# Retention sums in column tiles of the attention sums' bank, and retention scores copied by ScalarE and masked by GpSimd

### What does this kernel compute?

```python
xn = layernorm(x)
# branch 1: retention, 16 heads, key width 8, value width 16
qr, kr = rotary(xn @ Wq + bq), rotary((xn @ Wk + bk) * 8 ** -0.5)
mask = where(i >= j, exp(decay_h * (i - j)), 0);  mask = mask / sqrt(mask.sum(-1))
qk = (qr @ kr.T) * mask
qk = qk / clip(abs(qk.sum(-1)), 1)
o = group_norm(qk @ v)                       # over the 16 values of a head
s = (silu(xn @ Wg + bg) * o) @ Wo + bo
# branch 2: a transformer layer, 16 heads of width 8, 8 experts (top 2) and a shared one
X = xn + softmax(q @ k.T * 8 ** -0.5) @ v @ wo
moe = shared_swiglu(h2) + sum(combine_e * ((silu(h2 @ gate_e) * (h2 @ up_e)) @ down_e))
out = x + s * silu(X + moe)
```

### What does the change do?

- The decays move into the rotary tables: q carries exp(decay (i+1)), k its inverse, and the mask is one triangle of ones for all heads. The decayed q (qd) serves scores and states alike.
- The value weights and biases are centred over each head once at the start, so the group mean need not be subtracted.
- A retention sum is now computed transposed (17 values x 128 tokens), chunk c in column tile c, into the bank of the attention sums, whose weights are widened by 17 zero columns. The state's part is accumulated there too. One ScalarE copy and four transposes carry both kinds of sums.
- ScalarE copies the retention scores out of PSUM, and GpSimd multiplies them with the triangle.

```diff
-            def earlier_chunks(b):
...
-                    mm(bankof(use)[:, 0:H * DV1], qd[:, c, :], state[:, c - 1, :]).then_inc(*full(use))
...
+            def ret_sums(b, h, joined):
+                g, m = divmod(h, HG)
+                pe.wait_ge(*masked.count(b, h + 1))
...
+                def part(c):
+                    return bankof(f"OU{g}")[SLOT * c:SLOT * c + DV1, m * P:(m + 1) * P]
...
                 for c in range(NT):
-                    ins_ = mm(bankof(use)[:, c * w:(c + 1) * w], rsc[:, h % 2, c * P:(c + 1) * P], vr[:, c, h, :])
-                ins_.then_inc(*full(use))
+                    ins_ = mm(part(c), vr[:, c, h, :], rsc[:, h % 2, c * P:(c + 1) * P],
+                              start=(m == 0 and not joined), stop=(c == 0), skip_group_check=True)
+                for c in range(1, NT):
+                    ins_ = mm(part(c), state[:, c - 1, h * DV1:(h + 1) * DV1], qd[:, c * P:(c + 1) * P],
+                              start=False, stop=True, skip_group_check=True)
+                if m == HG - 1:
+                    ins_.then_inc(*full(f"OU{g}"))
...
# TensorE, in a step
                     if C:
                         gate(c, u)
+                    if (A or Bs) and j == 1 and g:
+                        sums_transposed(i, g - 1, A)
                     if A and n:
-                        ret_sums(i, n - 1)
+                        ret_sums(i, n - 1, Bs)
...
-                    if Bs and j == 1 and g:
-                        att_out(b, g - 1)
...
# ScalarE
+            def ret_copy(b, h):
+                use = f"rs{h}"
+                a.wait_ge(*bank_full(use, b))
+                a.copy(rsc[:, h % 2, :], bankof(use)).then_inc(*read(use))
+
+            def retention_sums(i, g, joined):
...
+                o = bankof(f"T{g}").rearrange("p (m c w) -> p c m w", m=HG, w=SLOT)
+                heads = slice(g * HG, (g + 1) * HG)
+                a.copy(Uv[:, :, heads, :], o[:, :, :, 0:DV])
+                a.activation(Us[:, :, heads], o[:, :, :, DV], ACT.Square).then_inc(*read(f"T{g}"))
...
# VectorE: its ret_mask, ret_add and group_means are gone
...
# GpSimd
+            def ret_mask(b, h):
+                cs = "p (c s) -> p c s"
+                scores = rsc[:, h % 2, :].rearrange(cs, c=NT)
+                p.wait_ge(*bank_read(f"rs{h}", b))
+                p.tensor_tensor(scores, scores, causal[:].unsqueeze(1).to_broadcast([P, NT, P]),
+                                ALU.mult).then_inc(masked.sem, 1)
...
                 for n in range(H):
                     if C:
                         weight(c, n + U0)
-                    if A and n and n % HG == 0:
-                        centre(i, n // HG - 1)
+                    if A:
+                        ret_mask(i, n)
                     if A and n > HG and n % HG == 1:
+                        square(i, n // HG - 1)
+                    if A and n > HG and n % HG == 2:
                         scale(i, n // HG - 1)
```

More of the change, by code:

```diff
@@ L48 @@
 MROWS = ROWS + 2
+OU = DV1 + DK1
 NEXT = 6
@@ L64, in shape_tables @@
     i = np.arange(P)
[L65 to L68, removed]
+    causal = i[None, :] >= i[:, None]
+    qdec = np.tile(np.repeat(np.exp(decay[:, None] * (i[None, :] + 1)), DK, axis=0), (1, NT))
+    kdec = np.tile(np.repeat(np.exp(-decay[:, None] * (i[None, :] + 1)), DK, axis=0), (1, NT)) * DK ** -0.5
     cdec = np.repeat(np.exp(decay * P), DK)[:, None]
-    slot = (np.arange(D)[:, None] // DK % HG == np.arange(HG)[None, :]) * DK ** -0.5
-    bd = (np.arange(D)[:, None] // DK == np.arange(H * DV1)[None, :] // DV1)
+    slot = (np.arange(D)[:, None] // DK % HG == np.arange(HG)[None, :])
+    bd = (np.arange(D)[:, None] // DK == np.arange(H * DV1)[None, :] // DV1) * cdec
     a = np.arange(S)
     sums = -np.expm1(decay[None, :] * (a[:, None] + 1)) / -np.expm1(decay)[None, :]
-    nrm = np.sqrt(sums).reshape(NT, P, H).transpose(1, 0, 2).reshape(P, NT * H)
+    floor = GN_EPS * sums.reshape(NT, P, H).transpose(1, 0, 2).reshape(P, NT * H)
     return {
-        "cos": cos, "sin": sin, "mask": mask.reshape(P, H * P), "qdec": qdec, "kdec": kdec, "cdec": cdec,
-        "slot": slot, "bd": bd, "nrm": nrm, "ident": np.eye(P), "iota": np.tile(np.arange(E), (P, NT)),
+        "cos_q": cos * qdec, "sin_q": sin * qdec, "cos_k": cos * kdec, "sin_k": sin * kdec, "causal": causal,
+        "cdec": cdec, "slot": slot, "bd": bd, "floor": floor, "ident": np.eye(P), "iota": np.tile(np.arange(E), (P, NT)),
     }
@@ L101, in bank_uses @@
     front = ["xnT", "hT", "rq", "rqs", "rk", "rks", "aq", "ak"] + [f"vg{c}" for c in range(NT)]
-    front += ["kT"] + [f"st{c}" for c in range(NT - 1)] + [f"in{c}" for c in range(1, NT)]
+    front += ["kT"] + [f"st{c}" for c in range(NT - 1)]
     uses = [(n, i % 2) for i, n in enumerate(front)]
     for n in range(H):
-        uses += [(f"U{n - 1}", 5)] * (n > 0) + [(f"rs{n}", 5)]
-        uses += [(f"mx{n}_1", 0), (f"mx{n}_0", 0)]
-    uses += [(f"U{H - 1}", 5), ("av", 1), ("mT", 0)]
+        g, j = divmod(n, NT)
+        uses += [(f"mx{n}_1", 0)] + [(f"T{g - 1}", 5)] * (j == 1 and g > 0)
+        uses += [(f"mx{n}_0", 0), (f"rs{n}", 5)]
+    uses += [(f"T{G - 1}", 5), ("av", 1), ("mT", 0)]
     uses += [("yT0", 2), ("yT1", 3), ("sp", 2)]
     for g in range(G):
-        uses += [(f"O{g}", 4)]
+        uses += [(f"OU{g}", 4)]
         for j in range(NT):
             uses += [(f"sc{g}{j}{half}", 2) for half in range(2)]
-            if j == 1 and g:
-                uses += [(f"OT{g - 1}", 2)]
-    uses += [(f"OT{G - 1}", 2), ("ctxT", 3), ("xp", 2), ("h2T", 3), ("lg", 2), ("wT", 3)]
+    uses += [("ctxT", 3), ("xp", 2), ("h2T", 3), ("lg", 2), ("wT", 3)]
     for u in range(UNITS):
@@ L146, in build @@
         ident = sb("ident", [P, P])
-        cos, sin = sb("cos", [P, S]), sb("sin", [P, S])
-        mask = sb("mask", [P, H, P])
-        qdec, kdec, cdec = sb("qdec", [P, P]), sb("kdec", [P, D]), sb("cdec", [P, 1])
+        cos_q, sin_q, cos_k, sin_k = (sb(n, [P, S]) for n in ("cos_q", "sin_q", "cos_k", "sin_k"))
+        causal, cdec = sb("causal", [P, P]), sb("cdec", [P, 1])
         slot = sb("slot", [P, HG])
         bd = sb("bd", [P, H * DV1])
-        nrm = sb("nrm", [P, NT * H])
+        floor = sb("floor", [P, NT * H])
         iota = sb("iota", [P, NT, E])
@@ L256, in build @@
         st_done = sig("state_step_done", NT - 2)
-        cleared = sig("first_chunk_cleared", 1)
-        gnp = sig("group_norm_pool_step", 5 * G)
-        gnv = sig("group_norm_vector_step", 7 * G)
+        masked = sig("retention_scores_masked", H)
+        centred = sig("value_weights_centred", 0)
+        ctx_done = sig("context_done", G)
+        gnp = sig("group_norm_pool_step", 4 * G)
+        gnv = sig("group_norm_vector_step", 3 * G)
         m_done = sig("neg_max_step", 3)
@@ L330, in _ @@
                 ld(dst[:], ins[name])
-            for dst, name in ((cos, "cos"), (sin, "sin"), (qdec, "qdec")):
+            for dst, name in ((cos_q, "cos_q"), (sin_q, "sin_q"), (cos_k, "cos_k"), (sin_k, "sin_k")):
                 ld(dst[:], tabs[name])
@@ L336, in _ @@
             ld(b_vg[:, 2 * D:4 * D], bass.AP(ins["bg"].tensor, 0, [[0, P], [1, 2 * D]]))
-            for dst, name in ((slot, "slot"), (kdec, "kdec"), (cdec, "cdec"), (bd, "bd"), (nrm, "nrm")):
+            for dst, name in ((slot, "slot"), (cdec, "cdec"), (bd, "bd"), (floor, "floor"), (causal, "causal")):
                 ld(dst[:], tabs[name], late_loaded)
-            ld(mask[:], tabs["mask"].rearrange("p (h s) -> p h s", h=H), late_loaded)
             for dst, name in ((w_av, "wv"), (w_ao, "wo"), (w_rt, "router_w")):
@@ L476, in states @@
                        vr[:, c, :, :].rearrange("p h v -> p (h v)")).then_inc(*full(use))
-            def earlier_chunks(b):
[L480 to L486, removed]
-                    mm(bankof(use)[:, 0:H * DV1], qd[:, c, :], state[:, c - 1, :]).then_inc(*full(use))
-                pe.wait_ge(*vr_done.count(b, NT))
-                pe.wait_ge(*krm_done.count(b, 1))
             def ret_scores(b, h):
@@ L498, in ret_scores @@
                     ins_ = mm(bankof(use)[:, c * P:(c + 1) * P], krm[r, m, c * P:(c + 1) * P],
-                              qr[r, c * P:(c + 1) * P])
+                              qd[r, c * P:(c + 1) * P])
                 ins_.then_inc(*full(use))
[L502 to L506, removed]
-                for c in range(NT):
-                    ins_ = mm(bankof(use)[:, c * w:(c + 1) * w], rsc[:, h % 2, c * P:(c + 1) * P], vr[:, c, h, :])
-                ins_.then_inc(*full(use))
+            def ret_sums(b, h, joined):
+                g, m = divmod(h, HG)
+                pe.wait_ge(*masked.count(b, h + 1))
+                if m == 0 and not joined:
+                    pe.wait_ge(*bank_free(f"OU{g}", b))
+                if h == 0:
+                    pe.wait_ge(*st_done.count(b, st_done.per))
+                    pe.wait_ge(*bank_read(f"st{NT - 2}", b))
```

(178 more changed lines are left out.)

85 lines of the change are left out of this document (22 added, 63 removed).

### What does the profiler show before the change?

One profiled execution on the slowest core, in us unless ns is written; L12 is line 12 of the kernel. 1 busy time (PEld: TensorE's weight loads), 2 busy tenths in 40 slices (PEclk: granted clock), 3 DMA queues, 4 the chain that ended last, 5 costly groups with the idle time before them and its releaser, 6 DMA issues.

```text
span 2629.7 us, 40769 instructions
## 1 busy us (share of the span) xinstructions
PE 2305.9 (88%) x12608; PEld 1378.9 (52%) x12608; DVE 1840.2 (70%) x3716; ACT 936.3 (36%) x1409; POOL 823.0 (31%) x788
## 2 busy tenths in 40 slices
PE   4889899897979889797988989798898989998876
PEld 2756555554545555454555545455554545555332
DVE  5746587686858768685876868587686858777333
ACT  1023333333434344333433433343343434343431
POOL 1212234242423423242432324243232424324112
PEclk8565799998989999999999989899998989999989
DMA  6020302213040221304021130402213040211111
GB/s 195 1 62 1 111 17 80 57 57 84 21 117 20 82 59 54 83 21 119 17 91 49 54 83 21 119 17 89 51 54 83 21 119 17 88 47 59 33 33 32
DMA packets 94337, 158.89 MB, mean 60 GB/s; under 512 B 9248, under 2 KB 38816, under 8 KB 89888
## 3 DMA queue, kind: packets, MB, share of 16 engines
q1 hardware_dynamic: 75680, 122.38, 15.9%
q10 hardware_dynamic: 18432, 33.56, 4.3%
HBM read 83.30 MB, written 39.06 MB: 47 GB/s over the span
## 4 chain that ended last, share of the span: by engine, by line
PE 49%; issue 26%; DVE 14%; POOL 6%; ACT 2%; DMA 2%; SPq 1%; DVEq 1%; POOLq 0%; ACTq 0%
PE psum L438 47%; POOL hid L1365 3%; DVE hid L997 2%; DVE rsc L838 2%; PE psum L444 2%; POOL gn L1339 1%; DVE mx L905 1%; DVE xn L780 1%; DVE hn L785 1%; DVE hid L1003 1%; DVE rot L794 1%; DMA d_w<-rows_T 1%; POOL rs L1356 1%; POOL U L1328 1%; DVE gn L863 0%
## 5 line engine op out<-in xcount | busy, mean ns | idle before, releaser
L1175 ACT ACTIVATE arena<-psum 128x1024 f32<-128x1024 f32 x512 | 524.5, 1024 | 950.6 <-PE psum L438 950.6
L1365 POOL TENSOR_TENSOR hid<-hid,wbc 128x512 f32<-128x512 f32 x256 | 340.6, 1330 | 1415.5 <-DVE hid L1003 1415.5
L905 DVE TENSOR_REDUCE mx<-psum 128x2 f32<-128x1024 f32 x512 | 624.3, 1219 | 212.9 <-PE psum L438 210.7
L438 PE MATMUL psum<-qr,krm 32*128 32x128 f32 x2048 | 304.4, 292 | 20.2 <-DVE U L852 20.2
L438 PEld LDWEIGHTS psum<-aqx,akx 26*128 26x128 f32 x1024 | 97.5, 187 | 419.6 <-issue 355.1
L438 PEld LDWEIGHTS psum<-vr,rsc 128*128 128x128 f32 x2048 | 288.0, 207 | 52.4 <-DVE rsc L838 26.6
L438 PE MATMUL psum<-hid,w_down 128*128 128x512 f32 x576 | 310.6, 625 | 1.3 <-POOL hid L1365 1.3
L438 PEld LDWEIGHTS psum<-qr,krm 32*128 32x128 f32 x2048 | 282.7, 202 | 54.3 <-DVE U L852 45.1
L997 DVE SCALAR_TENSOR_TENSOR hid<-hid,psum 128x512 f32<-128x512 f32 x288 | 196.6, 683 | 131.0 <-ACT hid L1222 131.0
L438 PE MATMUL psum<-arena,vt 128*9 128x512 f32 x2048 | 281.2, 622 | 1.8 <-ACT Os L1181 1.3
L438 PE MATMUL psum<-vr,rsc 128*128 128x17 f32 x2048 | 274.1, 267 | 7.2 <-DVE rsc L838 7.2
(11 more groups left out here) (175 smaller groups left out, 2908.7 us busy)
## 6 DMA issues: line engine op xcount, KB each, us to landing
wbc<-d_w ACTq DMA_DIRECT2D x128, 256.0 KB, 3.3
aqx<-aqp SPq DMA_DIRECT2D x16, 1024.0 KB, 4.6
akx<-akp SPq DMA_DIRECT2D x16, 1024.0 KB, 7.7
aqp<-d_aq SPq DMA_DIRECT2D x64, 192.0 KB
akp<-d_ak SPq DMA_DIRECT2D x64, 192.0 KB
d_aq<-aq_hi SPq DMA_DIRECT2D x32, 256.0 KB, 3.0
d_ak<-ak_hi SPq DMA_DIRECT2D x32, 256.0 KB, 3.8
x_in<-in_x SPq DMA_DIRECT2D x16, 256.0 KB, 9.0
```

The lines of the kernel that those rows point to most:

```text
L438: return pe.matmul(o, l, r, start=start, stop=stop, **kw)
L905: v.tensor_reduce(mx[:, i, h:h + 2], pair(use), AX_X, ALU.max).then_inc(*read(use))
L1175: a.activation(PT[:, k:k + 2, :], pair(use), ACT.Exp).then_inc(*read(use))
L1365: p.tensor_tensor(t, t, wbc[:, e % WB, :], ALU.mult).then_inc(hidw.sem, 1)
```

### What were the times without the change?

| | |
|---|---|
| time, median of 3 runs | 2642.8 us (2639.15 to 2648.01) |
| profiled execution: time, span | 2631.33 us, 2629.7 us |
| granted clock, mean | 0.919 |
| PE / PEld busy | 2305.9 us (88%) / 1378.9 us (52%) |
| DVE / ACT / POOL busy | 1840.2 us (70%) / 936.3 us (36%) / 823.0 us (31%) |
| chain that ended last | PE 49%, issue 26%, DVE 14%, POOL 6%, ACT 2%, DMA 2% |
| mask multiply, DVE L838 | 256 x 685 ns, 175.3 us |
| additions into U, DVE L851 and L852 | 256 x 213 ns and 256 x 153 ns, 93.8 us |
| weighting of a hidden unit, POOL L1365 | 256 x 1330 ns, 340.6 us |
| power of the group norm, POOL L1339 | 64 x 2902 ns, 185.7 us |

### What was predicted before the run?

The ring through GpSimd's mask was to bound the step at 7.4 us against 6.26: 250 us more, about -25 for transposes, -25 for earlier-state matmuls, +35 at iteration ends, giving 2875 us (2780 to 2960).

### Did it help?

The edit cost 14.7% of the run time.

The changed kernel took 3037.1 us (median of 4 runs, 3035.2 to 3038.9) beside 2645.4 us for the kernel before on the same chip: a ratio of 1.1475, 95% interval 1.1433 to 1.1516. It is slower by 392 us, where 230 us were forecast.

A forecast was written before the change was run, and what follows sets the result against it.

The forecast's parts named there:

- the ring: Steady loop: up projection, weighting, GpSimd's mask, next step's sums, up projection again; 7.4 us a step against 6.26, 250 us more.
- The transposes inside the loop vanish in that wait: Transposes in the steady loop: hidden in TensorE's wait for GpSimd's mask, about -25 us.
- The end of an iteration: Last head of each iteration: its late mask and a longer reduction after it cost about 35 us.
- The savings: TensorE work: retention sums from 0.96 to about 0.55 us a step, and 1.89 us of earlier-state matmuls a batch.
- The earlier-state matmuls: Separate TensorE matmuls with the earlier states, 1.89 us in each batch: they go away, giving back about 25 us.
- The other side that the prediction named: GpSimd's masks come in time, so 0.4 us a step and 1.89 us a batch are saved: about 2535 us; faster 0.08.

### Why was the prediction wrong in its size?

- **The direction and the ring were right, and the ring is the main cause.** The prediction said that GpSimd masks a head only after it has weighted the same step's hidden unit, that this needs the step's last matmul, and that a step would take 7.4 us in place of 6.26. A plain step took 7.37 us, and each part of the ring came out within about 0.1 us of its forecast; 1.11 us more in 16 steps of 14 iterations is 249 us, against the 250 forecast. That the order does it, not GpSimd's slower multiply, was shown by masking before weighting with nothing else changed: 2764.0 us against 3037.1, 273 us of the loss of 392.
- **The step that failed: inside the loop nothing was charged beyond the ring's 1.1 us a step.** The prediction went through the rest with "The transposes inside the loop vanish in that wait", and put the bank that they fill, the other work ahead of the mask on GpSimd, and the clock at nothing, without a reason. The table shows where that fails. It has the mean time of a stretch in the two traced executions (2631.3 and 3036.0 us), over 13 iterations that have all three parts; a step runs from the sums of one head to those of the next.

| us in an iteration | before | changed | more | forecast |
|---|---|---|---|---|
| eight plain steps | 50.7 | 59.3 | 8.6 | 8.8 |
| three steps with the wait for the shared bank | 23.0 | 28.6 | 5.5 | 1.5 |
| two steps with GpSimd's long block | 13.2 | 20.3 | 7.1 | 2.2 |
| first step | 6.3 | 9.6 | 3.3 | 1.1 |
| last step and all outside the steps | 59.3 | 64.4 | 5.1 | 2.9 |
| whole iteration | 152.6 | 182.2 | 29.6 | 16.5 |

- **The shared bank.** The transposes vanish, but the bank that they fill is the one that the next head's scores go to: the kernel's list of bank uses puts both into bank 5. In three steps of each iteration TensorE must wait until ScalarE has emptied it, which stands behind an exponential in ScalarE's order: 65.8 us of waiting, in the same ring. Emptying the bank before the exponential, with nothing else changed, gave 96 us back (2940.7 us in place of 3037.1); with GpSimd's mask put before its weighting as well it gave 126 us (2638.0 us in place of 2764.0).
- **GpSimd's long block** was not priced: in step 7 of the sixteen GpSimd has the group norm's power and the next batch's norm ahead of weighting and mask, TensorE waited 4.30 us, not 1.1, and its granted clock was 0.54 after that. No run took this block away; with both orders changed TensorE still waited 2.41 us for it, and the two steps still took 18.0 us.
- **The clock was taken as constant.** The prediction had every stall cost its own length. The granted clock over the sixteen steps fell from 1.00 to 0.95, and over the whole run from 0.919 to 0.879. With the mask put before the weighting, the three steps with the wait of 1.47 us took 9.5 us on the mean, and 6.5 us once the bank was emptied earlier: read from the two traced executions, the wait cost 3.0 us, twice its length. The first step of an iteration shows the same in the changed kernel: the first mask came about 2.1 us late, in 11 of 13 iterations the step then took 8.8 to 10.8 us (granted clock 0.50 to 0.52 from 1431 to 1437 us), and in the other two 7.4 us.
- **The end of an iteration was undersized.** It was given 35 us beyond the ring, 2.5 us in each of 14 iterations. From the last up projection's end to the transposes of the context went 9.1 us on the mean of 14 iterations (7.03 to 9.57), where the kernel before took 4.0 us. The late mask is 2.44 us of these 5.1, 1.1 of them already counted in the ring; most of the rest is the last four down instructions, up to 3.62 us in place of 1.88, at a granted clock of 0.70 over the stretch.
- **The savings were sized too high.** The earlier-state matmuls went as said, 1.89 us a batch. The sums were to save 0.4 us a step, from 0.96 us to 0.55; at the rate that the prediction names, fourteen instructions of 128 columns make 0.46 us. They took 0.63 us, and what counts is when the next matmul starts: 0.56 us after the sums' start in place of 0.81, while the sums start 0.1 us later after the last gate matmul. So a plain step without any wait is 6.15 us, 0.11 us below the kernel before. The other side that the prediction named, 2535 us, was out of reach by putting the masks in time alone: with both orders changed the kernel took 2638.0 us, a ratio of 0.9977 (0.9950 to 1.0003).

Thus the forecast of 2875 us missed 162 us not in the ring, whose eight plain steps came out as said, but in what it left at nothing. Of the 13.1 us an iteration above the forecast, 4.9 lie in the two steps with GpSimd's long block, 4.0 in the three steps with the shared bank, and 2.2 each in the first step and at the end. By the runs the bank weighs more than these 4.0 us say: without its wait those steps took 7.4 to 7.6 us, below the 7.7 of the kernel before, which a forecast that took 6.26 us for every step could not see. The parts are not independent, since a wait taken out at one place is partly met at the next and each changes the clock; how they split to the microsecond stays open. That the clock alone carries the difference between 65.8 us of waiting and 126 us gained was read from the stretches, and not tried by itself.

### What carries over to other kernels?

When work moves to another engine, its length matters less than its place in that engine's order: write down what the op in front of it waits for, and follow that back until it either leaves the loop or comes back to the op itself. A ring that closes once per step sets the step, however idle the engines are, and a swap of two lines can open it. When two results share a bank of PSUM, the memory that the matmuls of these traces write, look for the engine that empties the first, and for what stands before that in its order.

### What did the hardware show?

- TensorE's clock fell after short waits, though not after each. With the mask put before the weighting, the 4.40 us up to a wait's end (1407.0 to 1411.4) held 2.97 us of matmuls at a granted clock of 1.00; the work right after it, without a gap, ran at 0.50 (1413.0 to 1417.0), and at 1.00 again from 1419.0 on. In the changed kernel's plain steps, waits of 1.13 us in 7.37 left the clock at 1.00, and of 15 waits of 1.46 us in the kernel with the mask first six did. The Trainium skill ("TensorE: Matmul & The Clock Gate", Part 1, "What's actually happening") says that the throttled state is the default and that activity releases it; the trace agrees, with a granted clock of 0.54 after the 3.90 us without a matmul.
- Narrow outputs in four column tiles overlapped in float32: fourteen matmul instructions with 17 columns of weights and 128 moving columns took 0.63 us together (1454.49 to 1455.12, 0.3 us each), where eight with 128 columns of weights and 17 moving took 0.96 us.
- GpSimd's multiply of 128x512 float32 took 1267 ns, where VectorE's from PSUM took 685 ns. The Trainium skill ("GPSIMD Engine Reference", 3.1 "Elementwise — side-by-side cycle accounting") gives a ratio of 1.96 for an addition of two float32 inputs of 2048 elements; the 1.85 here is near it, for a multiply of 512 elements in which VectorE read one input from PSUM.
